# Rope attention over 32-partition groups, with paired row products, maxima turned by products, and spare products

## What was changed

The parts of k and q are now written to DRAM as three groups of 8 rows and one more row (minus one on the side of the keys, zero on that of q), and read back so that each head lies in its own group of 32 partitions, with four heads over the partitions and four groups (`g`) in the free axis. The masks and their copies are gone: a unit makes 8 score products of 24 rows by 128 columns, alternating between two groups of 32 partitions and two accumulator banks, and 8 transposed ones of 25 rows. The row maxima of two units are written with stride 32 into a cleared tile, turned by four 128x128 products with an identity, and added by VectorE to a copy of q (`with_maxima`). The loop is four steps deep instead of one; in every second unit two products of 512 columns whose result nobody reads go to bank 7 (`busy(2, 7)`). The transfers come in the order 0, 2, 1, 3. Columns of the output weights are ordered anew on the host. In `gqa`, two hand-overs of two parts become four, and on GpSimd the norm goes ahead of a split.

```diff
@@ -46,6 +46,7 @@
 MASKED = 1e30
+ROWS = 3 * HD + 1
 TWO_PI_INV = 0.15915494309189535
@@ -86,7 +87,7 @@
         cw_tab = {f: nc.dram_tensor(f"cw_tab{f}", [E, T], F32, kind="Internal").ap() for f in (0, 3)}
-        turned = nc.dram_tensor("turned", [8, P, 2, H], F32, kind="Internal").ap()
+        turned = nc.dram_tensor("turned", [8, 4 * GL, ROWS, H], F32, kind="Internal").ap()
@@ -292,6 +303,11 @@
             return 4 * u + b, c, v
+
+        def head_rows(v, x, rows):
+
+            at = 32 * (2 * v + x)
+            return slice(at, at + rows)
@@ -400,28 +420,40 @@
-                def write(t):
+                def write_hi(t):
+                    sp.wait_ge(rp_hi, 8 * a + t + 1)
+                    for s in (0, 2 if rot_place(t)[0] == "k" else 1):
+                        sp.dma_start(turned[t, :, HD * s:HD * s + HD, :], f32(rot[:, t % 4, 0])
+                                     ).then_inc(rp_wr[t % 2], 16)
+
+                def write_lo(t):
                     low, n = low_parts(t)
+                    s = 1 if rot_place(t)[0] == "k" else 2
                     sp.wait_ge(low, 4 * a + n)
-                    sp.dma_start(turned[t], f32(rot[:, t % 4])).then_inc(rp_wr[t % 2], 16)
+                    sp.dma_start(turned[t, :, HD * s:HD * s + HD, :], f32(rot[:, t % 4, 1])
+                                 ).then_inc(rp_wr[t % 2], 16)
                     side, u, m = rot_place(t)
-                    dst, arrived, parts = (K_all, k_in, (0, 0, 1)) if side == "k" else (f32(q_aug), q_in, (0, 1, 0))
-                    sp.wait_ge(rp_wr[t % 2], 16 * (4 * a + t // 2 + 1))
-                    for s, part in enumerate(parts):
-                        sp.dma_start(dst[32 * s:32 * s + 32, GL * m:GL * m + GL, half(u)],
-                                     turned[t, :, part, :].rearrange("(g r) t -> r g t", g=GL)
-                                     ).then_inc(arrived[u][m], 16)
-
-                write(0)
-                read(0)
-                write(1)
-                write(2)
-                read(1)
-                read(2)
-                for t in range(3, 8):
-                    write(t)
+                    if t == 0:
+                        sp.wait_ge(s_one, 8 * 16)
+                    if t == 2:
+                        sp.wait_ge(s_clear, 1)
+                    dst, arrived = (K_all, k_in) if side == "k" else (q_aug, q_in)
+                    sp.wait_ge(rp_wr[t % 2], 48 * (4 * a + t // 2 + 1))
+                    for j in range(4):
+                        sp.dma_start(f32(dst[32 * j:32 * j + ROWS, GL * m:GL * m + GL, half(u)]),
+                                     turned[t].rearrange("(g j) r t -> j r g t", j=4)[j]).then_inc(arrived[u][m], 16)
+
+                for t in (0, 2, 1, 3):
+                    write_hi(t)
+                    write_lo(t)
+                    read(t)
+                write_hi(4)
+                for t in range(4, 8):
+                    write_lo(t)
+                    if t < 7:
+                        write_hi(t + 1)
                     read(t)
@@ -515,6 +547,8 @@
                     pool.wait_ge(x_out, 2 * p)
+                if a == 0:
+                    pool.memset(f32(q_aug), 0.0).then_inc(s_clear, 1)
                 pool.memset(v9[:, B * HEADS * 9:], 0.0)
@@ -524,22 +558,10 @@
                 def rest(t):
+                    low, _ = low_parts(t)
                     pool.wait_ge(rp_hi, 8 * a + t + 1)
                     pool.tensor_tensor(rot[:, t % 4, 1, :], rot_a[t % 4], f32(rot[:, t % 4, 0, :]),
-                                       ALU.subtract).then_inc(rp_klo, 1)
-
-                def masked(w):
-                    b, c, v = unit(w)
-                    if w % 8 == 0:
-                        pool.wait_ge(k_in[b // 4][c], 48 * (a + 1))
-                    if w % UNITS >= 4:
-                        pool.wait_ge(st_mm, 2 * (w - 4) + 2)
-                    shape = [96, 2, 4, S]
-                    pool.tensor_tensor(k_msk[0:96, w % 4],
-                                       K_all[0:96, GL * c + 2 * v:GL * c + 2 * v + 2, b * S:b * S + S]
-                                       .unsqueeze(2).to_broadcast(shape),
-                                       col[0:96, 2:6].unsqueeze(1).unsqueeze(3).to_broadcast(shape),
-                                       ALU.mult).then_inc(km, 1)
+                                       ALU.subtract).then_inc(low, 1)
@@ -547,17 +569,13 @@
                 add(3)
-                masked(UNITS * a)
-                masked(UNITS * a + 1)
-                add(4)
-                rest(4)
-                masked(UNITS * a + 2)
-                add(5)
-                rest(5)
-                for i in range(3, UNITS):
-                    masked(UNITS * a + i)
-                    if i in (3, 5):
-                        add(6 + i // 5)
+                pool.wait_ge(v_mm, a + 1)
+                for w in row_max:
+                    c = pool.memset(f32(w), 0.0)
+                c.then_inc(m_clear, 1)
+                for t in range(4, 8):
+                    add(t)
+                    rest(t)
@@ -771,14 +784,6 @@
-                def max_row(w):
-                    b, c, v = unit(w)
-                    g = GL * c + 2 * v
-                    act.wait_ge(mt_mm, w + 1)
-                    act.activation(q_aug[96:100, g:g + 2, b * S:b * S + S],
-                                   PS[0:4, 7, 0:2 * P].rearrange("p (g t) -> p g t", g=2),
-                                   ACT.Copy).then_inc(mt_ok, 1)
-
                 def probs(w, g):
@@ -796,23 +801,18 @@
-                act.wait_ge(rp_klo, 4 * (a + 1))
                 w0, n0 = UNITS * a, 16 * a
-                for i in range(UNITS + 1):
-                    w, n = w0 + i, n0 + i // 2
-                    if i % 2 == 0 and i >= 6:
-                        attn_hi(n - 3)
-                    if i >= 1:
-                        max_row(w - 1)
-                    if i % 2 == 1 and i >= 3:
-                        o_copy(n - 1)
-                    for g in range(2):
-                        if i >= 1:
-                            probs(w - 1, g)
+                for i in range(UNITS + 4):
+                    if i % 2 == 1 and i >= 9:
+                        attn_hi(n0 + (i - 9) // 2)
+                    if 3 <= i < UNITS + 3:
+                        for x in range(2):
+                            probs(w0 + i - 3, x)
+                    if i % 2 == 1 and i >= 5:
+                        o_copy(n0 + (i - 5) // 2)
                     if i in (3, 5):
                 act.activation(exp_seed[:], col[:, 6:7], ACT.Sqrt)
-                o_copy(n0 + 15)
                 attn_hi(n0 + 14)
@@ -973,11 +973,11 @@
                                        ACT.Copy).then_inc(l_pT, 1)
-                    for u in range(2):
-                        act.wait_ge(l_av, 2 * g + u + 1)
+                    for x in range(4):
+                        act.wait_ge(l_av, 4 * g + x + 1)
                         act.activation(
-                            lo_hi_t[:, :, half(u)].rearrange("p h (b t) -> p b h t", b=4),
-                            PS[:, 4 + 2 * u:6 + 2 * u, :].rearrange("p a (b h t) -> p (a b) h t", b=2, h=2),
+                            lo_hi_t[:, :, quarter(x)].rearrange("p h (b t) -> p b h t", b=2),
+                            PS[:, 4 + x, :].rearrange("p (b h t) -> p b h t", b=2, h=2),
                             ACT.Copy).then_inc(l_ohi, 1)
@@ -1106,41 +1106,45 @@
                     b, c, v = unit(w_)
-                    pe.wait_ge(km, w_ + 1)
                     wait_from_1(pe, at_mx, w_)
-                    for g in range(2):
-                        mm = pe.matmul(PS[:, g, :], q_aug[0:96, GL * c + 2 * v + g, b * S:b * S + S],
-                                       k_msk[0:96, w_ % 4, g].rearrange("p j t -> p (j t)"), start=True, stop=True)
+                    for g in range(GL):
+                        for x in range(2):
+                            rows = head_rows(v, x, 3 * HD)
+                            mm = pe.matmul(PS[:, x, g * S:g * S + S], q_aug[rows, GL * c + g, b * S:b * S + S],
+                                           K_all[rows, GL * c + g, b * S:b * S + S], start=True, stop=True)
                     mm.then_inc(lg_mm, 1)
-                def max_turn(w_):
-                    pe.wait_ge(at_mx, w_ + 1)
-                    wait_from_1(pe, mt_ok, w_)
-                    for g in range(2):
-                        tr = pe.transpose(PS[0:4, 7, g * P:g * P + P], row_max[:, w_ % 2, 4 * g:4 * g + 4], ident[:])
+                def max_turn(n):
+                    pe.wait_ge(at_mx, 2 * n + 2)
+                    wait_from_1(pe, mt_ok, n)
+                    for g in range(GL):
+                        tr = pe.matmul(PS[:, 7, g * P:g * P + P], row_max[n % 2][:, g, :], ident_r[:],
+                                       start=True, stop=True)
                     tr.then_inc(mt_mm, 1)
                     b, c, v = unit(w_)
```

(178 more changed lines are left out.)

9 lines of the change are left out of this document (1 added, 8 removed).

## The program it belongs to

```python
def reference(x, ctx, pos, mask, W):     # shortened: the eight layers by name
    x = x + rope_attention(x, ctx, pos, W.L0) + ...
def rope_attention(x, ctx, pos, W):      # layers L0, L2 and L3
    q = (x @ Wq).reshape(b, n, 32, 8)
    k, v = jnp.split(ctx @ Wkv, 2, axis=-1)          # 32 heads of 8 each
    q, k = apply_axial_rope(q, pos), apply_axial_rope(k, pos)
    logits = jnp.einsum('bqhd,bkhd->bhqk', q, k) / np.sqrt(8)
    w = jax.nn.softmax(logits, axis=-1)
    attn = jnp.einsum('bhqk,bkhd->bqhd', w, v)
    return attn.reshape(b, n, 256) @ Wout + bout
```

## The kernel as it stood

| what | value |
|---|---|
| time, median of 3 | 1286.44 us (1286.36 to 1289.59) |
| profiled execution: its own time, its span | 1288.41 us, 1286.6 us |
| TensorE busy | 1126.5 us, 88% |
| VectorE, GpSimd, ScalarE busy | 705.0, 662.7, 569.3 us |
| mean granted clock of TensorE | 0.955 of 2.4 GHz |
| moved by DMA | 88.32 MB, 69 GB/s |

### Profiler output for the unedited kernel

The page is one execution under the profiler, slowest core; times in us unless marked ns, Lnnn a source line. Parts: engine busy times, 40 slices in busy tenths (PEclk is TensorE's granted clock), DMA queues, the critical chain, the costliest instruction groups (busy, mean ns, idle before and its releaser), DMA issues.

```text
span 1286.6 us, 19489 instructions
## 1 busy us (share of the span) xinstructions
PE 1126.5 (88%) x7164; PEld 905.4 (70%) x7164; DVE 705.0 (55%) x1156; ACT 569.3 (44%) x1032; POOL 662.7 (52%) x453
## 2 busy tenths in 40 slices
PE   3799989999789999965887699989879989999997
PEld 3577758888677888754775567767657766888886
DVE  3566543333458787787896655544546564233323
ACT  4367543333344344322222457643346754333333
POOL 1577224666334445433787567414267722666664
PEclk8899989999989999986898999989999999999999
DMA  3740013444201110010000550031073011333332
GB/s 94 197 132 2 19 43 86 115 114 114 90 21 44 55 33 33 13 37 0 1 1 1 151 162 16 2 95 41 17 205 108 2 34 48 115 108 106 107 107 78
DMA packets 42025, 88.32 MB, mean 69 GB/s; under 512 B 6976, under 2 KB 14144, under 8 KB 41696
## 3 DMA queue, kind: packets, MB, share of 16 engines
q1 hardware_dynamic: 41952, 87.33, 23.4%
HBM read 73.55 MB, written 13.76 MB: 68 GB/s over the span
## 4 chain that ended last, share of the span: by engine, by line
PE 72%; DVE 15%; POOL 5%; ACT 4%; issue 2%; DMA 0%; POOLq 0%; SPq 0%; DVEq 0%; ACTq 0%
PE PS L371 16%; PE PS L373 15%; PE PS L372 15%; PE PS L1129 7%; PE PS L1142 4%; PE PS L1112 3%; PE PS L1394 2%; PE PS L1150 2%; PE PS L1120 2%; DVE AF L340 1%; POOL AR L538 1%; POOL AF L523 1%; PE PS L1367 1%; DVE AR L1755 1%; DVE AF L341 1%
## 5 line engine op out<-in xcount | busy, mean ns | idle before, releaser
L371 PE MATMUL PS<-h_hi_t,AR 128*128 128x512 f32 x560 | 223.9, 400 | 18.0 <-ACT AF L767 11.7
L372 PE MATMUL PS<-h_lo_t,AR 128*128 128x512 f32 x560 | 221.3, 395 | 0.0
L373 PE MATMUL PS<-h_hi_t,AR 128*128 128x512 f32 x560 | 221.0, 395 | 0.0
L574 POOL TENSOR_TENSOR AR<-AF,AR 128x256 fp32r<-128x256 f32 (+1 forms) x122 | 129.2, 1060 | 177.3 <-ACT AR L839 145.7
L1732 DVE TENSOR_TENSOR AF<-AF,PS 128x512 f32<-128x512 f32 x98 | 67.4, 688 | 268.4 <-ACT AF L854 267.9
L538 POOL TENSOR_TENSOR AR<-AF,col 96x1024 fp32r<-96x1024 f32 x96 | 184.3, 1921 | 54.4 <-PE PS L1129 54.4
L581 POOL TENSOR_TENSOR AF<-AF 128x512 f32<-128x512 f32 x78 | 129.7, 1663 | 133.9 <-DVE AF L1732 124.2
L854 ACT ACTIVATE AF<-PS 128x512 f32<-128x512 f32 x106 | 63.6, 600 | 256.1 <-PE PS L373 256.1
L1595 DVE TENSOR_REDUCE AF<-PS 128x8 f32<-128x1024 f32 x96 | 117.5, 1224 | 88.2 <-PE PS L1112 88.1
L371 PEld LDWEIGHTS PS<-h_hi_t,AR 128*128 128x128 f32 x560 | 107.1, 191 | 44.5 <-ACT AF L767 13.0
L371 PE MATMUL PS<-AR 128*128 128x512 f32 x308 | 127.4, 414 | 7.6 <-POOL AR L574 4.9
(11 more groups left out here) (214 smaller groups left out, 2076.0 us busy)
## 6 DMA issues: line engine op xcount, KB each, us to landing
AF<-in_ffn_w SPq DMA_DIRECT2D x53, 256.0 KB, 4.1
AF<-cw_tab SPq DMA_DIRECT2D x52, 256.0 KB, 3.9
turned<-AF SPq DMA_DIRECT2D x24, 512.0 KB, 4.8
AF<-turned SPq DMA_DIRECT2D x36, 256.0 KB, 4.4
AR<-turned SPq DMA_DIRECT2D x36, 256.0 KB, 4.5
AF<-in_ffn_w SPq DMA_DIRECT2D x53, 128.0 KB, 2.0
AF<-in_gqa_w SPq DMA_DIRECT2D x8, 640.0 KB, 4.7
AF<-in_ffn_w SPq DMA_DIRECT2D x8, 384.0 KB, 3.1
```

What stands on the lines that cost most here:

```text
L371: pe.matmul(dst, wh, mh, start=start and i == 0, stop=False)
L372: pe.matmul(dst, wh, ml, start=False, stop=False)
L373: last = pe.matmul(dst, wl, mh, start=False, stop=stop and i == len(sides) - 1)
L574: pool.tensor_tensor(w_lo_t[:, s, part], src, f32(w_hi_t[:, s, part]), ALU.subtract).then_inc(lo, 1)
```

## On the chip

Slower: a run takes 9.5% more time than it did.

The changed kernel is slower. It took 1435.97 us (median of 4, 1407.9 to 1463.64) against 1286.71 us before (median of 4). Two of its executions took 1407.9 and 1411.5 us at a mean granted clock of 0.86 and two 1460.4 and 1463.6 us at 0.82, and the ratio to before, 1.0951 (95% interval 1.0915 to 1.0987), and all that follows are of the first two. The profiled execution is the one of 1411.5 us, with a span of 1409.7 us.

A forecast was written before the change was run, and what follows sets the result against it. TensorE was taken to bound the rope stages' attention loop: 4.5 us a pair, 0.68 less, over 48 pairs 33 us, plus 3 us from the other attention, gave 1250 us, between 1226 and 1284.

The forecast's parts named there:

- TensorE's clock stays at 2.4 GHz, since few gaps are left: In the attention loops of the rope stages, TensorE's clock should stay at 2.4 GHz, for few gaps are left.
- Eight products in groups of 32 rows take 0.46 us: Score products in different 32-row groups overlap; each kind takes about 0.46 us a unit, 1.84 a pair.
- The strongest way to the other side: Row groups do not overlap: score products 3.7 us a pair, pair 6.4, kernel about 1345 us; slower overall had chance 0.19.
- TensorE's sum of 4.5 us a pair: In the attention loop: score products 1.84, value products 1.14, turning 1.1, spare products 0.4; 4.5 us a pair of units.
- the forecast 0.68: Saving per pair of units in the attention loop, 4.5 us against 5.18; over 48 pairs 33 us.
- The two spare products: Term of TensorE's time for a pair of units in the attention loop, put at 0.4 us.
- The turns: Term of TensorE's time for turning in a pair of units of the attention loop, put at 1.1 us.
- VectorE at 3.8 to 4.2 us a pair: In the attention loop, VectorE's 3.1 us a pair plus about 0.72 for adding turned maxima: 3.8, or 4.2 with handovers.
- Nothing lost ahead of the loop and behind it, 2 us saved against 2 lost: Each rope stage: 2 us saved ahead of the loop, set against 2 us lost in the deeper pipeline's tail.
- 3 us from the other attention: Finer handovers of the other attention, outside the rope stages, save 3 us in all.

## Review

### Why the prediction was wrong

It forecast a faster kernel, 1250 us. The kernel took 1408 to 1412 us (ratio 1.095), outside the range of 1226 to 1284. The step that failed is the one on TensorE's clock.

**TensorE's clock stays at 2.4 GHz, since few gaps are left: wrong, and the main cause.** In the first two of the three attention loops TensorE was busy without a gap, and from 80 and from 818 us on its clock was 0.50 (1.2 GHz) where the old kernel's loops ran at 1.00. A pair of units took 8.82 us there against 5.12 us in the third loop of the same trace, at 2.4 GHz; before, a pair took 5.18. Reckoning each stage near full clock by the third, the low clock makes an estimated 100.5 of the 123.1 us. Products that fill fewer of the array's rows bring the clock down though the engine is busy all the time. With the score products of the old kernel cut from 96 and 100 rows to 32, and nothing else touched, the clock of all three loops fell to 0.50, a pair took 10.41 us, and the kernel took 1519 us instead of 1287. With the row products of the changed kernel over all 128 rows (both operands from q) the clock was 1.00 in the stretches read of its loops and it took 1358 us. With eight spare full-width products instead of two it was 1.00 in the stretches read of all three loops as well, and the kernel took 1371 us though it did more; with none it was 0.50 in all three loops, and the kernel took 1433 us. Why the third loop of the changed kernel ran at 2.4 GHz from 1088 us to its end with the same products as the first two stays open, so the rows are shown as a cause of the fall but do not say at which products it comes.

The Trainium skill, "TensorE: Matmul & The Clock Gate", section "Part 1: The HAM clock gate", says that a hardware block sets the clock by how busy the engine has been lately. Read as busy time this would have kept the clock up, since the trace has TensorE busy for 6.00 of 6 us at 0.50; read as work in the array, it fits the runs that changed the rows and the spare products; the third loop, at 1.00 with the products of the first two, neither reading explains.

**Eight products in groups of 32 rows take 0.46 us: right in the mechanism.** The prediction had two in different groups overlap. It named two prices for eight of them, 0.57 and 0.46 us, and its sum used the lower; with the other, TensorE's sum would have been 4.9 us a pair. At full clock eight took 0.59 us or, sixteen together, 0.70 and in places 0.61; a pair of units had 1.88 us of them where 1.84 was forecast. With all eight in one group, and eight spare products in every second unit, they took 1.03 us at full clock, and the clock was 0.69 over the first loop (100 to 160 us). The strongest way to the other side, that the groups would not overlap because each product loads 128 columns of weights, did not happen; the kernel was slower for another cause, which none of its ways to the other side named. The prediction looked for a slow side in the cost of a product and treated the clock as settled.

**TensorE's sum of 4.5 us a pair: too low even at full clock.** It measured 5.12 us, so the loop would have gained 0.06 us of the forecast 0.68. Even near full clock the change did not pay: the third stage, with some 7 us at 0.50 near the start of its loop, took 8.4 us more than before. Two terms were mis-sized. The two spare products took 0.66 us with the step behind them, not 0.4. The turns took 0.59 for the maxima, 0.59 for the outputs and 0.26 for the last turn, 1.44 us, not 1.1. Each change between products of 24 rows and full products has a price, about 0.15 us by an estimate from two rates. With the row products over all 128 rows, eight of them and the four turns of the outputs behind took 1.30 us, 0.108 each, so that four turns come to 0.43; in the changed kernel they took 0.59. And its eight row products, four pairs that start 0.11 us apart, took 0.59 instead of 0.44. The Trainium skill, "TensorEngine Tiling (Array Packing)", section "Key Properties", says that a change of tiling mode drains the engine. The trace agrees, as the four turns took 0.59 us between row products of 24 and 25 rows and 0.38 between those of 128 rows; the turns of the maxima differed less, 0.59 against 0.54.

**VectorE at 3.8 to 4.2 us a pair: not the limit, as said.** In the third loop it was busy 11.20 of 16 us, which is 3.6 a pair. The addition of the turned maxima took 0.68 us where 0.72 was forecast, and VectorE waited for TensorE.

**Nothing lost ahead of the loop and behind it, 2 us saved against 2 lost: wrong by a few us a stage.** In the third stage, near full clock, the time to the first row maxima grew by 1.9 us and the tail behind the last by 3.9; the tails of the other two, which began at the low clock, grew by 9.5. A tail of four steps instead of one is priced in TensorE's time, and that price grows as the clock falls.

**3 us from the other attention: about right in size, its cause not tried.** The three stages between the first two rope stages took 4.6 us less (545.8 against 550.4); how much of that is the finer handovers was not tried alone.

### What to carry to other kernels

Before small-row products replace large ones, ask what TensorE's granted clock will be with them, and treat a fall to half as a case of its own with its own price: here it was worth 53 us in one stage (61.4 against 8.4), more than any saving in the products. Read the clock per stage beside the busy time, as 100% busy at 0.50 is possible; a quick test is to cut the rows of the old kernel's products and to look at that column: it fell from 1.00 to 0.50 here. And add the price of each change between products in row groups and full ones (about 0.15 us) before forecasting that halved products halve the loop.

### What the runs showed of the hardware

- TensorE's clock fell to 1.2 GHz and stayed there for over 100 us (80 to 202) while the engine was busy all the time; adding six full-width products to every second unit made the kernel 37 to 41 us faster.
- Zeros in one operand did not bring the clock down: in the old kernel the masks set 72 of the 96 rows of keys of a score product to zero and left 24, and its loops ran at 1.00.
- The same loop stood at either level in one execution: 0.50 in stages 1 and 2, 1.00 in stage 3.
- Products in two groups of 32 rows started together, one pair every 0.11 us, even where the instruction stream had all of one group first (0.60 us for eight); with all eight in one group they took 1.03 us.
